# Cross-attention scores in four 64x64 quarters, value products moved behind the scores of the other stream, and a second stream that trails by 40 steps

**Profile.** How to read it: one execution, slowest core, us unless ns; L and a number is a source line. 1 busy time by engine, 2 the same in 40 slices (tenths; PEclk the granted TensorE clock), 3 DMA queues, 4 the chain that set the end, 5 groups by cost and what they waited for, 6 DMA issues and landing times.

```text
span 563.8 us, 10354 instructions; the slowest of 8 cores (556.4 to 563.8 us)
## 1 busy us (share of the span) xinstructions
PE 457.8 (81%) x4160; PEld 283.3 (50%) x4160; DVE 352.9 (63%) x886; ACT 225.6 (40%) x379; POOL 146.4 (26%) x196
## 2 busy tenths in 40 slices
PE   4479977589986999579895899568998797899777
PEld 2325655325563566246661355325676363567535
DVE  4646757546657645689755556488765539875553
ACT  3424541124355221145452335155563336565331
POOL 5430010300010000100012000169872206997230
PEclk9678995589987999789995999698999699999969
DMA  5780001000010000000010000000000000000000
GB/s 108 189 249 2 1 11 25 4 0 1 14 26 1 1 0 2 0 1 2 1 25 15 0 2 1 0 1 2 1 3 1 2 0 1 2 1 2 2 1 37
DMA packets 9843, 10.43 MB, mean 18 GB/s; under 512 B 3858, under 2 KB 7108, under 8 KB 9796
## 3 DMA queue, kind: packets, MB, share of 16 engines
q1 hardware_dynamic: 9796, 9.77, 6.9%
HBM read 7.67 MB, written 0.52 MB: 15 GB/s over the span
## 4 chain that ended last, share of the span: by engine, by line
PE 60%; DVE 20%; ACT 11%; issue 4%; POOL 3%; DMA 1%; SPq 0%; DVEq 0%; POOLq 0%
PE bank_s L550 10%; PE bank_o L574 4%; ACT probs_t L626 3%; PE bank_j L1303 3%; PE bank_j L326 3%; PE bank_s L560 2%; PE bank_o L928 2%; PE bank_s L1232 2%; DVE row_max L661 2%; DVE probs L663 2%; PE bank_s L1474 2%; PE bank_j L586 2%; PE bank_s L909 2%; PE bank_s L915 2%; PE bank_o L1245 2%
## 5 line engine op out<-in xcount | busy, mean ns | idle before, releaser
L370 POOL TENSOR_TENSOR root<-var,minus_half 128x4 f32<-128x4 f32 x18 | 18.5, 1032 | 274.1 <-DVE var L343 274.1
L550 PE MATMUL bank_s<-keys,q_half 128*64 128x512 f32 x256 | 74.2, 685 | 3.1 <-ACT probs_t L626 1.0
L626 ACT ACTIVATE probs_t<-bank_s 128x512 f32<-128x512 f32 x64 | 34.7, 594 | 65.1 <-PE bank_s L560 65.1
L661 DVE TENSOR_REDUCE row_max<-bank_s 128x16 f32<-128x1024 f32 x24 | 29.4, 1224 | 32.0 <-PE bank_s L550 31.9
L574 PEld LDWEIGHTS bank_o<-values,probs_t 128*64 128x64 f32 x1024 | 35.1, 139 | 21.8 <-issue 14.9
L1369 POOL TENSOR_TENSOR keys<-keys 128x1024 f32<-128x1024 f32 x16 | 37.8, 2362 | 31.1 <-DVE keys L1411 31.1
L326 PE MATMUL bank_j<-ident,x_norm 128*128 128x128 f32 x72 | 23.4, 422 | 26.2 <-DVE x_norm L361 16.7
L635 ACT ACTIVATE probs<-probs 128x1024 f32<-128x1024 f32 x32 | 34.0, 1062 | 19.1 <-DVE probs L663 19.1
L560 PE MATMUL bank_s<-ident,probs 128*128 128x128 f32 x256 | 33.9, 275 | 6.3 <-ACT probs L635 6.3
L574 PE MATMUL bank_o<-values,probs_t 128*64 128x18 f32 x1024 | 34.8, 211 | 5.0 <-ACT probs_t L626 5.0
L560 PEld LDWEIGHTS bank_s<-ident,probs 128*128 128x128 f32 x256 | 28.4, 141 | 10.2 <-ACT probs L635 10.0
(11 more groups left out here) (286 smaller groups left out, 986.4 us busy)
## 6 DMA issues: line engine op xcount, KB each, us to landing
w<-in_moe SPq DMA_DIRECT2D x3, 512.0 KB, 7.1
w_qkv<-in_wqkv SPq DMA_DIRECT2D x2, 768.0 KB, 7.5
keys<-k_t SPq DMA_DIRECT2D x64, 16.0 KB
w_up<-in_up SPq DMA_DIRECT2D x2, 341.0 KB, 7.9
x<-in_x_in SPq DMA_DIRECT2D x2, 256.0 KB, 5.6
ctx<-in_ctx_t SPq DMA_DIRECT2D x2, 256.0 KB, 5.5
w_lo<-in_lo SPq DMA_DIRECT2D x2, 256.0 KB, 7.8
keys<-ctx SPq DMA_DIRECT2D x32, 16.0 KB
```

The costliest lines, as they stand in the source:

```text
L550: last = pe.matmul(st.bank_s[b * S:(b + 1) * S, c, :], st.q_half[c][:, tok], st.keys[:, :, tok], start=not masked, stop=True, skip_group_c ...
L626: act.activation(st.probs_t[:, c * PAIRS // 2:(c + 1) * PAIRS // 2, :], turned_4[:, c, :, :], ACT.Copy).then_inc(pt_ready.sem, 1)
L661: dve.tensor_reduce(st.row_max[:, :], source, AX, ALU.max).then_inc(max_ready.sem, 1)
```

**Timings so far.**

- time, median of 3: 565.13 us (563.78 to 566.08)
- the profiled execution's own time: 565.47 us
- its span, slowest core: 563.8 us
- PE, TensorE matmul, busy: 457.8 us (81%)
- DVE, VectorE, busy: 352.9 us (63%)
- ACT, ScalarE, busy: 225.6 us (40%)
- POOL, GpSimd, busy: 146.4 us (26%)
- chain that ended last: PE 60%, DVE 20%, ACT 11%
- granted TensorE clock of the cores: 0.891 to 0.902

**Reference program.**

```python
x = x + _L0_xattn_ref(_layernorm(x), ctx, ctx, ...)   # L1, L2, L3 likewise, each before its FFN
...
def _L0_xattn_ref(query, key, value, w_q, w_k, w_v, w_o):
    Q = (query @ w_q.T).reshape(B, L, 16, 8).transpose(0, 2, 1, 3)
    K = (key @ w_k.T).reshape(B, L, 16, 8).transpose(0, 2, 1, 3)
    V = (value @ w_v.T).reshape(B, L, 16, 8).transpose(0, 2, 1, 3)
    scores = jnp.einsum('bhqd,bhkd->bhqk', Q, K) / jnp.sqrt(jnp.float32(D_K))
    attn = jax.nn.softmax(scores, axis=-1)
    out = jnp.einsum('bhqk,bhkd->bhqd', attn, V)
    return out.transpose(0, 2, 1, 3).reshape(B, L, 128) @ w_o.T
...
```

**Patch.** Three things are changed in the cross-attentions. The two zero-padded query buffers become one, `q_t`, and a score product takes only the 64 rows in which its heads lie, so the four products of a tile use four 64x64 quarters of the array. They now wait together for both copies of the previous tile's transposed weights. The scores are issued 4 steps into a round, where they were at its start, and the value products and the output projection 10 steps in; the division and residual on VectorE move with them. The second stream starts 40 steps behind the first, where it was 8. The clearing of the query buffers at the start falls away.

```diff
--- before.py
+++ after.py
@@ -26,7 +26,8 @@
 GSEQ = GTOK // S
 ROUND = 16
 AFTER = ROUND // 2 + 1
-LAG = ROUND // 2
+LAG = 5 * ROUND // 2
+SCORES_AT, WEIGH_AT = ROUND // 4, ROUND // 2 + 2
 HEADS = 16
 HD = P // HEADS
 PAIRS = HEADS // 2
...
@@ -201,7 +202,7 @@
                 self.x_norm = own("x_norm", [P, GT, P])
                 self.x_t = own("x_t", [P, GTOK])
 
-                self.q_half = [own(f"q_half{c}", [P, GTOK]) for c in range(2)]
+                self.q_t = own("q_t", [P, GTOK])
                 self.probs = own("probs", [P, HEADS, S])
                 self.probs_t = own("probs_t", [P, PAIRS, P])
                 self.row_max = own("row_max", [P, HEADS])
...
@@ -538,17 +539,20 @@
                         pe.wait_ge(v_odd.sem, v_odd.at(0))
                         if masked:
                             pe.wait_ge(copied_16, 5 if name == "L3" else 4)
-                    for c in range(2):
+                    for c in range(2 if masked else 0):
                         if u:
                             pe.wait_ge(pt_ready.sem, pt_ready.at(2 * u - 1 + c))
-                        if masked:
-                            pe.matmul(st.bank_s[:, c, :], ident_16[:, :],
-                                      mask[:, :].unsqueeze(1).broadcast_to([P, KH, S]),
-                                      start=True, stop=False, skip_group_check=True)
+                        pe.matmul(st.bank_s[:, c, :], ident_16[:, :],
+                                  mask[:, :].unsqueeze(1).broadcast_to([P, KH, S]),
+                                  start=True, stop=False, skip_group_check=True)
+                    if u:
+                        pe.wait_ge(pt_ready.sem, pt_ready.at(2 * u))
+                    for c in range(2):
+                        rows = slice(c * HALF_P, (c + 1) * HALF_P)
                         for b in range(2):
                             tok = slice((2 * u + b) * S, (2 * u + b + 1) * S)
-                            last = pe.matmul(st.bank_s[b * S:(b + 1) * S, c, :], st.q_half[c][:, tok],
-                                             st.keys[:, :, tok], start=not masked, stop=True,
+                            last = pe.matmul(st.bank_s[b * S:(b + 1) * S, c, :], st.q_t[rows, tok],
+                                             st.keys[rows, :, tok], start=not masked, stop=True,
                                              skip_group_check=masked)
                     last.then_inc(scored.sem, 1)
 
...
@@ -599,24 +603,25 @@
                         turn_probs(k)
                     if 0 < k:
                         turn_o(k - 1)
+                    yield from pause(SCORES_AT)
                     if k + 1 < GT:
                         scores(k + 1)
+                    yield from pause(WEIGH_AT - SCORES_AT)
                     if 0 <= k < GT:
                         weigh_values(k)
                     if 0 < k:
                         project_o(k - 1)
-                    yield from pause(ROUND)
+                    yield from pause(ROUND - WEIGH_AT)
 
             def scalar(act):
                 use_table(act, TABLE_EXP)
                 if project:
                     act.wait_ge(q_in_psum.sem, q_in_psum.at(1))
-                    act.wait_ge(st.edges, 4)
                     rows = slice(0, HALF_P)
                     if bq is None:
-                        ins = act.activation(st.q_half[0][rows, :], st.bank_j[rows, :], ACT.Copy)
+                        ins = act.activation(st.q_t[rows, :], st.bank_j[rows, :], ACT.Copy)
                     else:
-                        ins = act.activation(st.q_half[0][rows, :], st.bank_j[rows, :], ACT.Identity, bias=bq[rows, 0:1])
+                        ins = act.activation(st.q_t[rows, :], st.bank_j[rows, :], ACT.Identity, bias=bq[rows, 0:1])
                     ins.then_inc(qt_ready.sem, 1)
                 yield from pause(ROUND // 2)
                 for k in range(-1, GT + 1):
...
@@ -689,24 +694,24 @@
 
                 if project:
                     dve.wait_ge(q_in_psum.sem, q_in_psum.at(1))
-                    dve.wait_ge(st.edges, 4)
                     rows = slice(HALF_P, P)
                     if bq is None:
-                        ins = dve.tensor_copy(st.q_half[1][rows, :], st.bank_j[rows, :])
+                        ins = dve.tensor_copy(st.q_t[rows, :], st.bank_j[rows, :])
                     else:
-                        ins = dve.tensor_scalar(st.q_half[1][rows, :], st.bank_j[rows, :], bq[rows, 0:1], None, ALU.add)
+                        ins = dve.tensor_scalar(st.q_t[rows, :], st.bank_j[rows, :], bq[rows, 0:1], None, ALU.add)
                     ins.then_inc(qt_ready.sem, 1)
                 yield from pause(ROUND // 2)
                 for k in range(-1, GT + 1):
-                    yield from pause(ROUND // 4)
+                    yield from pause(SCORES_AT)
                     if k + 1 < GT:
                         softmax_shift(k + 1)
+                    yield from pause(WEIGH_AT - SCORES_AT)
                     if 0 <= k < GT:
                         divide(k)
                     if 0 < k:
                         residual(k - 1)
                         keep_stats(k - 1)
-                    yield from pause(ROUND * 3 // 4)
+                    yield from pause(ROUND - WEIGH_AT)
 
             return Stage(ROUND // 2 + ROUND * (GT + 2), stride=1, tensor=tensor, scalar=scalar, vector=vector, gpsimd=gpsimd)
 
...
@@ -1097,7 +1102,7 @@
                 pe.wait_ge(xt_ready.sem, xt_ready.at(0))
                 for copied in keys_out:
                     pe.wait_ge(copied.sem, copied.at(0))
-                pe.wait_ge(st.edges, 4)
+                pe.wait_ge(st.edges, 2)
                 wait_loaded(pe, "mix")
                 out_k = bank_k.rearrange("p (b t) -> p b t", t=S)
                 pe.matmul(out_k, w_now["k"][:, :], now, start=True, stop=False)
...
@@ -1562,11 +1567,6 @@
             blank_values(dve, streams[0])
             for st in streams:
                 dve.memset(st.floored[:, :, 1], 1e-24).then_inc(floor_drawn, 1)
-            blank_queries(dve, streams[0])
-
-        def blank_queries(eng, st):
-            for c in range(2):
-                eng.memset(st.q_half[c][:, :], 0.0).then_inc(st.edges, 1)
 
         def blank_rest(pool):
 
```

More of the change, by code:

```diff
@@ L364, in vector @@
                     dve.wait_ge(xt_in_psum.sem, xt_in_psum.at(1))
-                    dve.tensor_copy(st.q_half[1][half:P, :], st.bank_j[half:P, :]).then_inc(xt_ready.sem, 1)
+                    dve.tensor_copy(st.q_t[half:P, :], st.bank_j[half:P, :]).then_inc(xt_ready.sem, 1)
                 yield
@@ L380, in scalar @@
                 if halves:
-                    act.activation(st.q_half[0][0:half, :], st.bank_j[0:half, :], ACT.Copy).then_inc(xt_ready.sem, 1)
+                    act.activation(st.q_t[0:half, :], st.bank_j[0:half, :], ACT.Copy).then_inc(xt_ready.sem, 1)
                 elif layer is None:
@@ L1210, in local_attention @@
             crossed_qk = room[:, 4 * INNER:6 * INNER]
-            v_rows = [room[:, (6 + i) * INNER:(7 + i) * INNER] for i in range(2)] + [st.q_half[0][:, :]]
+            v_rows = [room[:, (6 + i) * INNER:(7 + i) * INNER] for i in range(2)] + [st.q_t[:, :]]
             square = st.probs[:, :, :]
@@ L1356, in scalar @@
                 act.wait_ge(xt_in_psum.sem, xt_in_psum.at(1))
-                act.wait_ge(st.edges, 4)
+                act.wait_ge(st.edges, 2)
                 act.activation(h_t[0:half, :], bank_p[0:half, :], ACT.Copy).then_inc(xt_ready.sem, 1)
@@ L1620, in draw_constants @@
             blank_values(pool, b)
-            blank_queries(pool, b)
             blank_rest(pool)
```

**Estimate beforehand.** The prediction took TensorE to bound the attention rounds, with VectorE just behind once the scores shrink. It summed 565 - 26 (scores) - 8 (filled holes) + 4 (tail) = 535 us, range 517 to 552.

**After the run.** The edit cost 14.3% of the run time.

The changed kernel takes 646.17 us (median of 4, 644.59 to 646.88), against 565.38 us for the kernel before: 1.143 times as long, 95% interval 1.1396 to 1.1463. The spans of the eight cores in the profiled execution are 641.5 to 642.6 us.

The account below looks back on a forecast made before the run.

Parts of the forecast that it names:

- the larger lag pulls the streams' normalisations apart and returns some 8 us: Between the streams' attentions: starting the second stream 40 steps behind fills TensorE's holes, returning some 8 us.
- The normalisations: Between 80 and 110 us: TensorE busy only 18.08 us at granted clock 0.55, holes the other stream could fill.
- the second stream alone at the end costs 4 us: Last normalisation and MLP, 27 us for both streams: with one stream alone they are bound by latency, charged 4 us.
- the scores in quarters take off 35 us of work, and that 26 us of it reach the end: Attention scores: 2.32 us per tile fall to about 1.24, 35 us in all; 26 us of that on the chain.
- the moved value products cost nothing: Attention rounds: value products moved behind the other stream's work should cost nothing, since ScalarE copies meanwhile.
- The clock as the rival cause of the loss: From the lag-8 experiment's expectation: thinner scores starve TensorE and lower its clock; above 600 us, clock near 0.80; no chance given.
- The strongest way to the slower side: Second stream repeats nearly the whole 27 us tail alone, VectorE passes only 18 us of scores' saving: 574 us; slower 0.06.

**Why the prediction was wrong.**

I forecast 535 us, and the kernel takes 646.17. The main cause is the second stream's lag of 40 steps. With the lag put back to 8 and all else kept the kernel takes 558.03 us, so the lag costs 88 us, where I had it gain 4 (8 us of filled holes less 4 us of tail); put alone into the kernel before, it gives 674.03 us. What it costs are waits within each attention that no tile of the other stream fills.

- **That the larger lag pulls the streams' normalisations apart and returns some 8 us.** This is the step that failed: the sign is wrong, and the cost measured is ten times the gain forecast. A stream has one score buffer, so its next scores wait until maximum, shift, exponential, transposes and copy of the tile before are through. The other stream's tile fills that loop only when it is in its rounds too. One such loop took 8.7 us from scores to scores with no tile of the other stream beside it, at a low TensorE clock. With a tile of each stream in hand one tile comes every 3.4 to 4.2 us in the second attention; with one stream alone it takes 8.9 to 12.3 us. In that attention no interval is of the long kind at 8 steps, at 24 steps two of seven are (612.4 us), at 40 steps four (646.17 us). From the first to the last tile the four attentions take 113.1, 172.7 and 213.4 us together. The other stage that runs meanwhile does not make up for it: with 100 us more in the attentions, the rest of the kernel got only 12 us shorter.
- **The normalisations.** I saw TensorE idle 12 of 30 us there and took it as room that the other stream would fill. TensorE waited 26.2 us ahead of the transposes of the normalisations in the kernel before and 30.3 us with the whole change at 8 steps, but 45.5 us at 40: the holes grew. That one wait serves both streams when they are 8 steps apart, and that each pays its own when they are further apart, fits these numbers and is not shown by itself. The instructions of both streams stand in one fixed order on each engine, so a wait of one also stops the other. In the longest of those intervals (12.3 us) the exponential of a tile started 2.7 us after its input was ready, behind a copy of the other stream. In another stretch of the same kernel (timeline: start us, us, engine, line, operation, idle time) the queries of one stream are ready at 119.28 us, but the transposes of the other stream's gates stand ahead and wait 2.04 us for VectorE, and the mask of the scores only starts behind them, at 121.42 us:

```profile
118.59 0.69 DVE L699 COPY q_t<-bank_j 64x512 f32<-64x512 f32 x1 [0.34 <-PE bank_j L530]
...
120.52 1.12 PE L818 MATMUL bank_j<-ident,gates 128*128 128x128 f32 x4 [2.04 <-DVE gates L882]
...
121.42 1.06 PE L545 MATMUL bank_s<-mask_L,ident 128*128 128x512 bf16 x2
```

  The Trainium skill, page PSUM — Partial Sum Buffer, section "Engine vs sequencer instructions", says that matmuls start and complete in program order; these rows agree.
- **That the second stream alone at the end costs 4 us.** Mis-sized: its last sum comes 14.8 us after that of the first, against 4.4 us in the kernel before, so the tail costs some 10 us.
- **That the scores in quarters take off 35 us of work, and that 26 us of it reach the end.** The first half was right in direction and size: the scores of a tile take 1.09 us where the clock is high (I had worked out 1.24 us), and with the lag at 8 their busy time was 39.6 us, 34.6 less than the 74.2 before. But the 2.32 us per tile that I started from mixes both clocks; at full clock the old scores took 1.94 us, so the quarters save 0.85 us there and not 1.08. The Trainium skill, page TensorEngine Tiling (Array Packing), section "Key Properties", says that tiles run loads and products in parallel; the fall from 1.94 to 1.09 us agrees. The second half was wrong. With the quarters alone the kernel gained nothing: in the profiled execution seven cores took 557.6 to 562.9 us and one 576.3, against 556.4 to 563.8 us before. On the slowest core scores fell from 74.2 to 49.3 us, while the transposes of the probabilities and the value products together rose by 22.9 us at a lower clock; from 50 to 75 us TensorE ran there at 1.2 GHz (granted clock 0.50), where it ran at 2.4 GHz before (1.00). On the fastest core the rise was 11.3 us against 27.8 us saved, and TensorE also waited 8.2 us instead of 3.1 ahead of the scores. How the loss divides between clock and waits stays open.
- **That the moved value products cost nothing.** They cost nothing and they gain: with quarters and move together, at 8 steps, the slowest core took 555.5 us and the fastest 542.7, against 576.3 and 557.6 with the quarters alone. TensorE's wait ahead of the scores was down to 2.5 us. The quarters gained only together with this move, and of the 26 us forecast 7 arrived in the kernel's time (558.03 against 565.18), 14 on the fastest core (556.4 to 542.7). The move without the quarters was not run.
- **The clock as the rival cause of the loss.** After the change the clock is 0.80 instead of 0.89, and TensorE is busy for longer with less work. But with useless products put into its waits the clock came back to 0.845 to 0.891, and the slowest core still needed 632.2 us instead of 642.6, the fastest 620.9 instead of 641.5. With the lag at 8, at clocks of 0.853 to 0.877 and without that work, the cores needed 542.7 to 555.5 us. So the clock carries at least some 10 us, about 20 on the fastest core, and the waits most of the rest. How much the filling itself cost there was not separated; at 8 steps it cost the fastest core 5 us and the slowest nothing.
- **The strongest way to the slower side** was put at 574 us by repeating the tail alone. It had the right sign, but priced the lag once at the end instead of in every attention.

**What to carry to other kernels.**

Two streams that share engines in a fixed order hide each other's waits where both are in the same loop. Here a distance of half a round did that, and whole rounds on top of it left each loop without a partner at both its ends. Price a larger distance by the interval between tiles with and without a partner, times the tiles left alone, at every stage, and not by the tail. Here an estimate from the second attention, four attentions times four such intervals times some 6 us more (10.0 against 3.7 on average), gives about 100 us; the lag cost 88. And when a product gets cheaper on TensorE, look at the granted clock and at the busy time of its neighbours before booking the gain.

**What the runs showed of the hardware that I had not expected.**

- Less work on TensorE can leave it busy for as long. With the scores in quarters alone, the slowest core had it busy 23.58 us of the stretch from 50 to 75 us at a granted clock of 0.50; the kernel before 22.81 us at 1.00.
- Useless products can be free, or nearly so. A busy time of 46.7 us in them, at a lag of 8 steps, left the time at 558.12 us against 558.03 without, and the cores' clocks went from between 0.853 and 0.877 to between 0.909 and 0.925. On the fastest core they cost 5 us (542.7 to 547.8). The Trainium skill, page TensorE: Matmul & The Clock Gate, section "What's actually happening", says that the default state is the throttled one and that activity releases it; these runs agree.
